# Two one-column additions in front of each pair of GpSimd gathers instead of three, in an attention layer followed by a deformable convolution

### What does this kernel compute?

```python
# x: attention output + skip, [4, 128, 64, 64]; G = 8 groups, KK = 9 taps, Cg = 16 channels
om = conv2d(conv2d(concat([feat_l, feat_up * 2]), W_off), W_om) + b_om
offset, mask = om[:, :2 * G * KK], sigmoid(om[:, 2 * G * KK:])
py, px = grid + tap + offset                      # one point per pixel, group and tap
val = bilinear(feat_up, floor(py), floor(px), py, px) * mask   # 4 corners each
out = relu(einsum('bgckhw,ogck->bohw', val, W_dcn) + b_dcn) + feat_l
```

### What was edited?

One constant goes from 3 to 2: each pair of gathers has two additions in front of it. The scratch tile `carrier` gets 36 columns fewer. The instructions of PE, DVE, ACT and SP stay as they are.

```diff
-RUN, RESTS = 2, 3
+RUN, RESTS = 2, 2
```

### What does the profiler show before the change?

How to read it: one execution, slowest core, us unless ns; L and a number is a source line. 1 busy time by engine, 2 the same in 40 slices (tenths; PEclk the granted TensorE clock), 3 DMA queues, 4 the chain that set the end, 5 groups by cost and what they waited for, 6 DMA issues and landing times. The chain is left out here.

```text
span 13949.0 us, 117646 instructions
## 1 busy us (share of the span) xinstructions
PE 7039.1 (50%) x35536; PEld 2721.9 (20%) x35536; DVE 5204.1 (37%) x5460; ACT 2385.2 (17%) x2844; POOL 11066.5 (79%) x23173
## 2 busy tenths in 40 slices
PE   5665554546555545545545545554655555454200
PEld 1122121222112212212212212122211221211100
DVE  3343444424344432344442344442434443234211
ACT  2222111112111112111112111111111111211000
POOL 0088888888888888888888888888888888888887
PEclk8888777777777777777877777777777777777655
DMA  3222111121111111112111111112111111111111
GB/s 95 67 80 74 29 29 29 28 58 29 28 29 29 28 29 29 24 29 62 28 29 29 24 29 29 28 29 53 35 28 29 29 28 29 29 24 29 24 23 23
DMA packets 474374, 494.24 MB, mean 35 GB/s; under 512 B 165808, under 2 KB 273712, under 8 KB 473648
## 3 DMA queue, kind: packets, MB, share of 16 engines
q0 software_dynamic: 294912, 302.58, 10.5%
q1 hardware_dynamic: 80816, 111.56, 3.0%
q10 hardware_dynamic: 97920, 71.35, 1.7%
HBM read 415.62 MB, written 69.21 MB: 35 GB/s over the span
## 5 line engine op out<-in xcount | busy, mean ns | idle before, releaser
L297 POOL DMA_INDIRECT g<-patches,idx x9216 | 8781.2, 953 | 2105.9 <-issue 2057.6
L526 PE MATMUL ps_x<-ident_s,val 128*128 128x128 f32 x1152 | 285.4, 427 | 4805.9 <-DVE val L729 4804.7
L726 DVE TENSOR_TENSOR g<-g,ps_x 128x4608 f32<-128x4608 f32 x128 | 634.2, 4954 | 5052.7 <-DMA g<-patches,idx 5048.6
L628 DVE TENSOR_REDUCE mx<-ring 128x1 f32<-128x1024 f32 x2048 | 2342.8, 1216 | 313.4 <-PE ring L454 313.4
L364 ACT ACTIVATE p<-ring 128x1024 f32<-128x1024 f32 x2048 | 1991.2, 1021 | 2106.8 <-PE ring L480 1807.3
L294 POOL TENSOR_TENSOR carrier<-carrier 128x1 f32<-128x1 f32 x13824 | 2266.5, 200 | 85.5
L454 PE MATMUL ring<-k,q 128*128 128x512 bf16 x4096 | 1468.5, 448 | 1226.7 <-DVE mx L628 831.7
L479 PE MATMUL ring<-q,k 128*128 128x512 bf16 x4096 | 1620.5, 396 | 287.8 <-ACT p L364 221.9
L480 PE MATMUL ring<-q,k 67*128 67x512 bf16 x4096 | 1611.3, 393 | 0.0
L376 ACT COPY vt<-ps_x 128x512 f32<-128x512 f32 (+1 forms) x384 | 171.1, 481 | 7619.2 <-PE ps_x L526 7619.2
L526 PEld LDWEIGHTS ps_x<-ident_s,val 128*128 128x128 f32 x1152 | 220.3, 216 | 4915.1 <-issue 3900.9
(11 more groups left out here) (94 smaller groups left out, 2855.2 us busy)
## 6 DMA issues: line engine op xcount, KB each, us to landing
g<-patches,idx POOLq DMA_INDIRECT x9216, 2.4
patch_in<-in_fpad ACTq DMA_DIRECT2D x544, 64.0 KB
patches<-patch_out ACTq DMA_DIRECT2D x136, 256.0 KB
k<-k_parts SPq DMA_DIRECT2D x96, 256.0 KB, 6.4
q<-q_parts SPq DMA_DIRECT2D x192, 128.0 KB, 3.1
k_parts<-v SPq DMA_DIRECT2D x16, 768.0 KB, 7.9
q_parts<-p SPq DMA_DIRECT2D x32, 384.0 KB, 2.6
p<-in_x SPq DMA_DIRECT2D x4, 2048.0 KB, 9.0
```

The source lines that it names most:

```text
L297: nc.gpsimd.indirect_dma_start(out=g[:, t % 2, j, :], out_offset=None, in_=patches[b], in_offset=bass.IndirectOffsetOnAxis(ap=idx[:, t, j: ...
L628: V.tensor_reduce(mx[:, n, c:c + 1], ring[u % 2][:, :, :], AX.XY, ALU.max).then_inc(ring_free[u % 2], 1)
L726: then(V.tensor_tensor(patch, patch, w4.unsqueeze(2).to_broadcast([128, SAMPLES * 4, GC]), ALU.mult))
```

### How long did it take before?

| | |
|---|---|
| median of 3 executions | 13945.7 us (13945.3 to 13953.13) |
| the profiled execution, its own time | 13950.84 us |
| its span from first to last instruction | 13949.0 us |
| share of the span in which PE, DVE, ACT, POOL were busy | 50%, 37%, 17%, 79% |
| gathers, additions at L294, additions at L271 | 9216, 13824, 128 |

### What happened to the run time?

Run time went down by 4.5%.

The changed kernel takes 13316.82 us (median of 8 executions, 13307.32 to 13324.12) where the kernel before takes 13948.59 us (median of 8): a ratio of 0.9547, 95% interval 0.9536 to 0.9558. That is 4.5% faster; the forecast was 13300 us. One of the eight executions of before took 23664.39 us and is left out of the ratio; the median of the other seven is 13947.32 us.

A forecast was written before the change was run, and what follows sets the result against it. GpSimd's issue of 4608 gather pairs was taken as the bound. Span 13949.0 - 645 = 13304 us, + 1.8 - 5.1 = 13301, stated as 13300 us; likeliest range 13240 to 13360 us, 8-in-10 range 13240 to 15150 us.

The forecast's parts named there:

- The bound: GpSimd, busy 79% of the span, waits for nobody from about 664 us on; its 4608 gather pairs set the time.
- The price of an addition: In front of each gather pair on GpSimd, one addition fewer saves 0.14 us: 4608 x 0.14 = 645 us.
- The stalls: Additions on GpSimd held up by VectorE operations, 55 us in all, were left in, so the saving stays 645 us.
- The 18 us: A third of the 55 us of held-up additions on GpSimd might go too, if the gap fell clear; not booked.
- The margin at an image's start: GpSimd's tile-first addition needs VectorE's sum from two tiles before; 1.9 us of 13.7 left, nothing booked, 15 us if off.
- slower rival: Gathers on GpSimd stretch when pairs come 1.46 us after the one ahead: 14820 to 15145 us, chance 0.41.
- The pause: Rival: pause before a pair's first gather grows from 0.15 to 0.29 us, time stays 13946 us (0.05); half gives 13620 us.

The follow-up runs named there:

- the second experiment: No addition in front of any pair of gathers, only the one at each tile's start, against two in the changed kernel: 12327.09 us, ratio to before 0.8837.

### Why was the prediction right, and the step that missed?

**The bound.** Right. GpSimd's own rows account for the whole of the 632.1 us, and what it saved came out of the waits of VectorE and TensorE.

**The price of an addition.** Right in kind and nearly in size. The sum took 0.14 us for each, 645 us. The additions' line fell by 658.8 us, 0.143 us each. Pricing by the mean of 200 ns would have given 922 us, since additions overlap. The experiments add a limit to the price: it holds from the second addition on, and the first costs 0.07 to 0.08 us, about half. The change went from three to two, so the limit didn't matter here.

**The stalls.** I left the 55 us of held-up additions in, because an operation of VectorE that holds GpSimd holds whatever comes next. In sum that held for this change: the additions lost 14 us more than the sum said, the gathers gained 13.2 us, and the two lines together fell by 645.6 us. How the stalls are shared out is less firm: the run with two additions and tile 3 moved has 1617.7 us for the additions and 8788.0 us for the gathers, 10 us more and 6 us less than here. The largest stalls did not move at all. VectorE's line L602, which caught additions in the earlier trace rows, runs at the start of each image. In the changed kernel it holds a gather at the second image, a gather at the third and a block of additions at the fourth:

```profile
2959.35 3.05 POOL L297 DMA_INDIRECT g<-patches,idx  x1 [0.15 <-issue]
...
6121.57 2.62 POOL L297 DMA_INDIRECT g<-patches,idx  x1 [0.15 <-issue]
...
9285.17 2.27 POOL L294 TENSOR_TENSOR carrier<-carrier 128x1 f32<-128x1 f32 x2
```

On VectorE, beside the first of these:

```profile
2959.16 2.41 DVE L602 TENSOR_SCALAR p<-p,gn 128x4096 f32<-128x4096 f32 x1
```

The gather that started 0.19 us behind it took 3.05 us instead of 0.96. In the kernel before, this operation held two gathers (2.76 and 2.81 us, at the second and fourth image) and one block of additions (2.56 us, at the third), so it held gathers as often as it does now. The Trainium skill (SBUF — State Buffer, the box on "The DVE blocks DMA trap") tells of such a case, the descriptors of a GpSimd DMA waiting while VectorE runs an operation in a two-port mode, and this row agrees. The 18 us that I had worked out by that rule as a further gain did not come with this change, since the two lines together fell by what the sum had said. With no addition left it did come, as the 41 us of the second experiment show. So the reason I gave, that whatever comes next is held, is true of L602 in all these rows, but not of all stalls.

**The margin at an image's start: missed.** I had worked out that 1.9 us of the 13.7 us were left, and booked nothing. GpSimd waited at two of the three places, 6.9 us in all. The timeline at one of them, GpSimd first:

```profile
6288.76 0.94 POOL L297 DMA_INDIRECT g<-patches,idx  x1 [0.30 <-issue]
6292.73 0.19 POOL L271 TENSOR_TENSOR carrier<-carrier 128x1 f32<-128x1 f32 x1 [3.03 <-DVE val L729]
```

and VectorE's tile 2 ahead of it, which no longer waits for its gathers, as I had said:

```profile
6091.40 4.95 DVE L726 TENSOR_TENSOR g<-g,ps_x 128x4608 f32<-128x4608 f32 x1
```

The working took the rows of one image start for all three, and let only two terms change. At this place, the third image, GpSimd's two tiles got 11.5 us shorter instead of 10.1, VectorE began tile 2 later by 2.1 us instead of 1.7 (3.7 us behind the addition at 6087.71 us, where it was 1.6), and from there to the end of the sum it took 201.0 us instead of 198.3, which I had taken to stay. That is 13.7 - 11.5 - 2.1 - 2.8 = -2.7 us. At the fourth image the wait is 3.8 us and another term made it: VectorE began tile 2 9.0 us behind GpSimd's addition, where it had been 1.4 us, with work of its own until then.

```profile
9246.30 0.20 POOL L271 TENSOR_TENSOR carrier<-carrier 128x1 f32<-128x1 f32 x1
9255.27 4.95 DVE L726 TENSOR_TENSOR g<-g,ps_x 128x4608 f32<-128x4608 f32 x1
...
9453.28 0.20 POOL L271 TENSOR_TENSOR carrier<-carrier 128x1 f32<-128x1 f32 x1 [3.84 <-DVE val L729]
```

At the second image the margin was 16.3 us before, and 6.2 us are left. So the step that failed is chiefly this term, VectorE's lateness at an image's start: 1.7 us was booked, and 0.3, 4.9 and 7.2 us came at the three places, with the change of the way to the sum counted in. The 15 us that I had set as the cost of being off by 5 us covers the 6.9 us. The two runs with tile 3 moved showed that the work in front of that tile is the cause, above all the new image's maxima:

```profile
6205.22 73.67 DVE L628 TENSOR_REDUCE mx<-ring 128x1 f32<-128x1024 f32 x64 [10.28 <-PE ring L454]
```

With no additions, the waits at the same places cost 75 us in one trace and 88 us in the other.

**The rest of the 17 us.** The median is 17 us above 13300. The rows give the gathers' 13.2 us and the 10.0 us in front of the tiles' first additions, of which 2.4 us is a first tile that came later (665.7 against 663.3 us), less the 14 us by which the additions fell further than the sum, and some 3 us of pauses: 13 us of the profiled span. The rest lies in how executions differ, 3 us: I had taken the profiled one to lie 5.1 us above the median, and with its 13318.7 us it lies 1.9 us above. The last 1 us is rounding.

**The rivals.** The stated range reached to 15150 us for the slower rival's sake; the likelier one, 13240 to 13360 us, holds the result. The pause did not grow back: it is 0.15 us behind one, two, three and four additions, and 0.30 us where none stands. Gathers did not get longer with a shorter distance, not at 1.46 us between pairs and not at 1.25 us in runs of 72. I gave this rival 0.41, because the trace of before held no pair closer than 1.6 us to the one ahead. Two rows spoke against it, and both were right: the second gather of a pair was already a gather without additions, and the gathers kept their pace where landing took up to 8.9 us.

What stays open is what GpSimd does in the 0.30 us between two gathers, and why an addition in between halves it.

### What carries over to other kernels?

When one engine issues without a wait, price an instruction on it from start to start, from rows with one more and one fewer of it: the mean duration overlaps, and the first one may hide in a pause that stands there anyway. Ask of every instruction that only passes time what it averts, and try the kernel without any of them, as well as with one less: here leaving all of them out gave 1620 us. Then look for the thinnest margin of the engines that follow; a slack worked out to 2 us from one place is no slack.

### What did the runs show of the hardware?

- A gather by indirect DMA of 128 rows of 256 bytes takes GpSimd 0.95 us and the next starts 0.30 us later, 1.25 us from start to start in runs of 72. In pairs the second started 1.26 us behind the first also where landing took up to 8.9 us.
- A one-column addition takes 0.20 us alone; each further one behind it adds 0.14 us. Behind a gather an addition starts after 0.02 us, and a gather behind an addition after 0.15 us, so the first one costs 0.07 to 0.08 us.
- VectorE's operation of 2.41 us on 128x4096 floats held a gather for 2.1 us. In the kernel before and in the changed one it held an instruction of GpSimd at each of three image starts, a gather at two of them and an addition at one.
